# Cross-attention and mixture of experts on one core: values of the next chunk right behind its queries, in a PSUM bank of their own

## The chip, the cores and the metric

One core of a Trainium2 chip runs the whole program. The metric is the device time of one execution in microseconds (us), the median of several runs. Five engines work side by side, each through a queue of its own in program order, and wait for each other at semaphores: TensorE (PE, matrix products), VectorE (DVE), ScalarE (ACT), GpSimd (POOL), and SyncE (SP), which starts the transfers.

## The reference

There are 32 sequences of 64 tokens, 256 features each, 16 heads of 16. A cross-attention block (queries from the normalised tokens, keys and values from a second input) and a block of eight experts with two chosen per token follow each other. Cut to what matters here:

```
q, k, v = proj(layernorm(x), Wq, bq), proj(ctx, Wk, bk), proj(ctx, Wv, bv)
scores  = clip(q @ k.T / 4, -50, 50), masked to -50 where attention_mask is 0
ctx     = softmax(scores) @ v
delta   = layernorm(rs * (ctx @ Wo.T + bo)) * gamma + beta
x = x + delta
x = x + experts(layernorm(x))      # gate, top 2 of 8, plus a shared expert
```

## The kernel before

The 2048 tokens are cut into eight chunks of 256 (`NCH`), four sequences (`BPC`) in a chunk. `attend(c)` exists on PE, ACT and DVE (and POOL) and does chunk c of the attention while it prepares chunk c + 1. Then `mix(g)` does the experts for four groups of 512 tokens. The order of each engine is written out by hand; there is no scheduler.

In `attend(c)` PE makes the scores of the first two sequences (`scores(c, 0)`), keys and queries of the next chunk, the scores of the other two sequences, then the weighted sums (`weigh`, one for each sequence), the output projection of the chunk before, the values of the next chunk, the last two weighted sums, the denominators, and transposes the normalised tokens of chunk c + 2 (`transpose_h`). Keys, queries and values of chunks 2 and later are products of split numbers, high and low parts, three products for each; those of chunks 0 and 1 are plain fp32.

ACT takes results out of PSUM: `take_q` places the queries (`qbd`), `take_k` the keys (`kt_sb`), `take_v` the values (`vbd`), `take_ht` the transposed tokens (`ht_hi`). It also makes the exponentials (`exp(c, b)`, `e_sb`), the normalised tokens (`h_sb`) and a scaling of the delta (`y_sb`).

DVE clips the exponentials (`cap(c, b)`, `p_sb`), rounds the second input (`round_ctx`, `ctx_hi`), takes the output projection (`take_delta`, `y_sb`) with its statistics (`sto`, `mvo`), divides (`divide`: `dent`, `rec`, `ctxn`) and makes the low part of the next tokens (`rest_of_ht`, `ht_lo`), which the queries need. In chunks 3 to 7 it also finishes the first block for an older chunk, in 1 and 2 it reads statistics and rounds weights.

POOL makes the low parts of the second input (`ctx_lo`) and of some weights, and small coefficients.

PSUM has eight banks: one for transposes (`b_t`), one each for queries and keys, two for scores, one for the weighted sums, one for the denominators and one for the output projection (`b_o`). Values go to the bank of the queries once these are taken:

```
pe.wait_ge(qt_ready, c)          # values(c), for c > 0
```

The trace shows names and shapes: `bank` is any of the single banks, `bank_s` the two of the scores, and L263 is the line of every matrix product of the attention.

Of the kernel before, what the change touches and what calls it, by code (L numbers as in the profile page):

```python
# [6 lines left out]
B, S, H = 32, 64, 256  # L7
NH, HD = 16, 16
# [3 lines left out]
P = 128  # L12
KT = H // P
CH = 256
NCH = TOK // CH
# [24 lines left out]
C_BQ, C_BK, C_BV, C_BD, C_BS, C_RS = 0, KT, 2 * KT, 3 * KT, 3 * KT + PM, 3 * KT + PM + 1  # L40
# [3 lines left out]
def xattn_moe(nc, x, ctx_t, mask_t, wq, wk, wv, wo, rows_bgb,  # L44
              wdn, wsg, wup, w5, ident_d, sel_d, out):
    f32, f32r, bf16 = mybir.dt.float32, mybir.dt.float32r, mybir.dt.bfloat16
    ALU = mybir.AluOpType
# [3 lines left out]
    with es:  # L51
# [3 lines left out]
        def sem(name):  # L55
# [86 lines left out]
        b_rows = es.enter_context(nc.psum_tensor("bank_s", [P, 1024], f32))  # L142
        high = [es.enter_context(nc.psum_tensor(f"bank{n}", [P, 512], f32)) for n in range(5, 8)]
        banks = [*low, b_rows[:, 0:512], b_rows[:, 512:1024], *high]
        b_t, b_q, b_k, b_s, b_pv, b_den, b_o = (banks[0], banks[1], banks[2], banks[3:5], banks[5],
                                                banks[6], banks[7])
        b_q0 = (banks[6], banks[5])
        b_k0 = (b_k, b_o)
        b_sg, b_gt, b_d, b_bc = banks[1], banks[2], banks[3:5], banks[5:7]

        b_bc_of = [(*b_bc, *b_d)] * (NG - 1) + [(*b_bc, b_sg, b_gt)]
# [109 lines left out]
        def _(pe):  # L261
            def matmul(o, w, m, first=True, last=True):
                return nc.tensor.matmul(o, w, m, start=first, stop=last)  # L263
# [35 lines left out]
                    project_parts(b_k, wk_hi, wk_lo, ctx_hi[:, c % 2], ctx_lo[:, c % 2], k_psum)  # L299

            def queries(c):
                pe.wait_ge(vbd_ready, c)
                if c == 1:
                    pe.wait_ge(ht_ready, 2)
                    project(b_q, wq_sb, ht_sb, q_psum)
                else:
                    pe.wait_ge(ht_lo_ready, c - 1)
                    project_parts(b_q, wq_hi, wq_lo, ht_hi, ht_lo, q_psum)
# [18 lines left out]
            def values(c, groups=range(BPC // 2)):  # L327

                if c:
                    pe.wait_ge(qt_ready, c)  # L330
                hi, lo, n = ctx_hi[:, c % 2], ctx_lo[:, c % 2], c % 2
                for g in groups:
                    o, keys_of = b_q[:, g * H:(g + 1) * H], slice(g * P, (g + 1) * P)
                    for k in range(KT):
                        if c < 2:
                            done = matmul(o, ctx_sb[:, n, k, keys_of], wv_sb[:, k, :], k == 0, k == KT - 1)
                        else:
                            matmul(o, hi[:, k, keys_of], wv_hi[:, k, :], k == 0, False)
                            matmul(o, hi[:, k, keys_of], wv_lo[:, k, :], False, False)
                            done = matmul(o, lo[:, k, keys_of], wv_hi[:, k, :], False, k == KT - 1)  # L340
                if groups[-1] == BPC // 2 - 1:
                    done.then_inc(v_psum, 1)
# [27 lines left out]

            def project_out(c):
                pe.wait_ge(ctxn_ready, c + 1)
                if c:
                    pe.wait_ge(t_ready, c)
                else:
                    pe.wait_ge(bias_ready, 1)
                for t in range(TPC):
                    for k in range(KT):
                        done = matmul(b_o[:, t * H:(t + 1) * H], ctxn[:, k, t * P:(t + 1) * P],
                                      wo_sb[:, k, :], k == 0, k == KT - 1)  # L380
                done.then_inc(o_psum, 1)

            def attend(c):
                nxt = c < NCH - 1
                if c:
                    pe.wait_ge(qt_ready, c)
                    pe.wait_ge(kt_ready, c)
                else:
                    pe.wait_ge(q0_ready, 2)
                    pe.wait_ge(k0_ready, 2)  # L390
                scores(c, 0)
                if c == 0:
                    transpose_h(1)
                    pe.wait_ge(attn_w_in, 16 * 2)
                    bias_through_wo()
                    queries(1)
                elif nxt:
                    keys(c + 1)
                    queries(c + 1)
                else:  # L400
                    transpose_h2(0)
                    transpose_h2(1)
                scores(c, 2)
                pe.wait_ge(vbd_ready, c + 1)
                weigh(c, 0)
                weigh(c, 1)
                if c:
                    project_out(c - 1)
                if nxt:
                    if c == 1:  # L410
                        pe.wait_ge(w_hi_ready, 3)
                        pe.wait_ge(w_rest, 1)
                    values(c + 1)
                else:
                    shared_and_gates(0)
                weigh(c, 2)
                weigh(c, 3)
                denominators(c)
                if c + 2 < NCH:
                    transpose_h(c + 2)  # L420
                elif not nxt:
                    logits_to_tokens(0)

            def bias_through_wo():

                for k in range(KT):
                    done = matmul(b_o[:, 0:H], vec_sb[:, C_BV + k:C_BV + k + 1].broadcast_to([P, P]),
                                  wo_sb[:, k, :], k == 0, k == KT - 1)
                done.then_inc(bias_psum, 1)

# [147 lines left out]
        def _(act):  # L578
# [24 lines left out]
            def take_q(c, slot):  # L603
                act.wait_ge(q_psum, c)
                for hf in range(KT):
                    done = place_q(c, slot, hf, b_q[:, hf * CH:(hf + 1) * CH])
                done.then_inc(qt_ready, 1)
# [15 lines left out]
            def take_v(c, rows=range(2)):  # L623
                act.wait_ge(v_psum, c + 1)
                to = vbd[:, c % 2].rearrange("p (g n) q r d -> p n r g q d", n=2)
                src = b_q[:, :].rearrange("p (g r q d) -> p r g q d", g=2, r=2, d=HD)
                for n in rows:
                    for par in range(2):
                        done = nc.scalar.activation(to[S * par:S * par + S, n, par],  # L629
                                                    src[S * n:S * n + S, par], ACT.Copy)  # L630
                if rows[-1] == 1:
                    done.then_inc(vbd_ready, 1)
# [9 lines left out]
            def attend(c):  # L642
                nxt = c < NCH - 1
                exp(c, 0)
                if c == 0:
                    take_ht(1)
                exp(c, 1)
                if not nxt:
                    take_h2t(0)
                    take_h2t(1)  # L650
                if 0 < c < NCH - 2:
                    normalise(c + 2)
                elif c == NCH - 2:
                    normalise2(0)
                    normalise2(1)
                if nxt:
                    take_q(c + 1, (c + 1) % 2)
                exp(c, 2)
                exp(c, 3)
                if c == 0:  # L660
                    normalise(2)
                    take_k(1)
                    take_ht(2)
                    take_v(1)
                elif nxt:
                    take_k(c + 1)
                    take_v(c + 1)
                else:
                    normalise2(2)
                    normalise2(3)  # L670
                    take_logits(0)
                    scale_delta(5)
                if 1 < c < NCH - 1:
                    scale_delta(c - 2)
                if 0 < c < NCH - 2:
                    take_ht(c + 2)
# [103 lines left out]
        def _(dve):  # L780
            V = nc.vector
# [54 lines left out]
            def take_delta(c):  # L836
                dve.wait_ge(o_psum, c + 1)
                V.tensor_tensor(chunk(y_sb, c).rearrange("p (t d) -> p t d", d=H),
                                b_o[:, :].rearrange("p (t d) -> p t d", d=H),
                                wobv_sb[:, :].unsqueeze(1).broadcast_to([P, TPC, H]),  # L840
                                ALU.add).then_inc(t_ready, 1)

# [43 lines left out]
            def attend(c):  # L886
                last = c == NCH - 1
                if c and not last:
                    rest_of_ht(c + 1)
                cap(c, 0)  # L890
                if c == 0:
                    round_projection(wk_hi, wk_sb)
                cap(c, 1)
                if c == 0:
                    round_projection(wq_hi, wq_sb)
                    rest_of_projection(1, wk_hi, wk_lo, wk_sb)
                    rest_of_projection(2, wq_hi, wq_lo, wq_sb)
                    bias_of_out()
                    round_projection(wv_hi, wv_sb)
                    round_ctx(2)  # L900
                if last:
# [25 lines left out]

            def bias_of_out():
                dve.wait_ge(bias_psum, 1)
                V.tensor_tensor(wobv_sb[:, :], b_o[:, 0:H], bo_sb, ALU.add).then_inc(bias_ready, 1)  # L930

            def split_h2t(c):

# [367 lines left out]
```

## Time and profile before

| | us |
|---|---|
| median of 3 runs | 172.72 |
| lowest, highest | 171.88, 172.91 |
| profiled execution, its time | 172.51 |
| its span | 170.7 |
| PE busy in the span | 164.6 |
| DVE, ACT, POOL busy | 132.6, 121.1, 66.5 |

The span is what the trace covers; the time of the profiled execution has 1.8 us more around it. A product's time in the trace includes its way through a pipeline, so that successive products overlap: what one costs is the distance from its start to the next one's.

### The profile page before, as it was taken

The numbers are of one execution on the slowest core, as the hardware profiler recorded it, in microseconds if no ns is written. First come the engines' busy times: TensorE is split into PE (matmuls) and PEld (weight loads), VectorE is DVE, ScalarE is ACT, GpSimd is POOL, SyncE is SP. The second block draws the span as 40 slices with busy tenths as digits, with TensorE's granted clock in tenths as the row PEclk, the third lists the DMA queues.
The fourth block names the chain that finished last, engine by engine and source line by source line (L and its number), as shares of the span: only waits on it lengthen the run. The fifth ranks groups of instructions, "written<-read, shape, count | busy, mean of one in ns | idle before, by whom it ended". The sixth has DMA issues, their size and how long they took to land.

```text
span 170.7 us, 4371 instructions
## 1 busy us (share of the span) xinstructions
PE 164.6 (96%) x1696; PEld 137.3 (80%) x1696; DVE 132.6 (78%) x381; ACT 121.1 (71%) x237; POOL 66.5 (39%) x124
## 2 busy tenths in 40 slices
PE   7999999999999999999999899999999999999992
PEld 5887769879798798787997768769877986896891
DVE  0849769879798798787966998999899852984643
ACT  3087689977989979979999975759687547805700
POOL 2353560774873846828346426054033200020000
PEclk9999999999999999999999999999999999999999
DMA  5979440020010200000000000000020030003003
GB/s 171 383 249 365 165 132 4 2 65 0 8 59 4 61 4 0 0 4 4 2 4 0 6 0 0 0 4 0 23 102 0 4 109 13 0 4 123 0 0 123
DMA packets 7133, 9.37 MB, mean 55 GB/s; under 512 B 625, under 2 KB 5194, under 8 KB 7114
## 3 DMA queue, kind: packets, MB, share of 16 engines
q1 hardware_dynamic: 6826, 8.58, 14.7%
q10 hardware_dynamic: 288, 0.52, 1.0%
q8 instruction: 13, 0.21, 0.5%
q14 instruction: 6, 0.05, 0.1%
HBM read 7.01 MB, written 2.10 MB: 53 GB/s over the span
## 4 chain that ended last, share of the span: by engine, by line
PE 80%; DVE 13%; ACT 2%; issue 2%; POOL 1%; POOLq 0%
PE bank L263 42%; PE bank_s L263 17%; PE bank L508 14%; PE bank L499 3%; DVE p_sb L815 3%; PE bank L273 3%; DVE h2t_lo L936 1%; PE bank L441 1%; DVE ctxn L830 1%; DVE y_sb L861 1%; DVE ctxn L834 1%; DVE sto L846 1%; ACT qbd L599 1%; DVE y_sb L858 1%; DVE st L866 1%
## 5 line engine op out<-in xcount | busy, mean ns | idle before, releaser
L815 DVE TENSOR_SCALAR p_sb<-e_sb,e_cap 128x512 f32<-128x512 f32 x32 | 20.0, 646 | 4.5 <-ACT e_sb L639 4.4
L716 ACT ACTIVATE g_sb<-bank_s,const_sb 128x512 f32<-128x512 f32 x16 | 11.0, 686 | 14.2 <-PE bank_s L263 14.1
L263 PE MATMUL bank_s<-qbd,kt_sb 64*128 64x128 f32 x256 | 18.6, 285 | 0.3 <-ACT e_sb L639 0.3
L639 ACT ACTIVATE e_sb<-bank_s 128x512 f32<-128x512 f32 x32 | 17.6, 604 | 1.7 <-PE bank_s L263 1.6
L599 ACT ACTIVATE qbd<-bank,bq_place,const_sb 128x256 f32<-128x256 f32 x30 | 14.5, 563 | 6.0 <-PE bank L263 5.9
L611 ACT ACTIVATE kt_sb<-bank,bk_par,const_sb 128x256 f32<-128x256 f32 x30 | 14.8, 602 | 5.2 <-PE bank L263 5.2
L263 PEld LDWEIGHTS bank_s<-qbd,kt_sb 64*128 64x128 f32 x256 | 15.5, 187 | 3.4 <-issue 2.1
L508 PE MATMUL bank<-wup_hi,gc_hi 128*128 128x256 f32 x64 | 15.8, 287 | 0.2 <-ACT gc_hi L721 0.2
L263 PE MATMUL bank<-wo_sb,ctxn 128*128 128x256 f32 x64 | 15.8, 390 | 0.0
L508 PE MATMUL bank<-wup_lo,gc_hi 128*128 128x256 f32 x64 | 15.2, 279 | 0.0
L1153 POOL TENSOR_SCALAR ve<-mv 128x2 f32<-128x2 f32 x8 | 1.5, 191 | 33.3 <-DVE mv L872 33.3
L629 ACT ACTIVATE vbd<-bank 64x256 f32<-64x256 f32 x32 | 12.1, 378 | 2.4 <-PE bank L263 2.1
L263 PE MATMUL bank_s<-h2t_hi,wdn_hi 128*128 128x512 f32 x32 | 13.2, 412 | 0.0
L263 PEld LDWEIGHTS bank<-wo_sb,ctxn 128*128 128x128 f32 x64 | 11.6, 189 | 2.0
L263 PE MATMUL bank_s<-h2t_lo,wdn_hi 128*128 128x512 f32 x32 | 12.6, 393 | 0.0
L263 PE MATMUL bank_s<-h2t_hi,wdn_lo 128*128 128x512 f32 x32 | 12.6, 392 | 0.0
L1207 POOL TENSOR_TENSOR e<-base_e,dl 128x4 f32<-128x4 f32 x4 | 4.0, 1006 | 21.5 <-DVE dl L948 21.5
L508 PEld LDWEIGHTS bank<-wup_hi,gc_hi 128*128 128x128 f32 x64 | 12.0, 188 | 0.4 <-ACT gc_hi L721 0.3
L721 ACT ACTIVATE gc_hi<-g_sb 128x512 fp32r<-128x512 f32 x16 | 9.8, 630 | 3.6 <-DVE g_sb L998 3.6
L508 PEld LDWEIGHTS bank<-wup_lo,gc_hi 128*128 128x128 f32 x64 | 12.0, 188 | 0.0
L998 DVE TENSOR_TENSOR g_sb<-g_sb,bank 128x512 f32<-128x512 f32 x10 | 6.4, 678 | 7.0 <-PE bank_s L263 3.1
L263 PE MATMUL bank<-p_sb,vbd 128*32 128x64 f32 x512 | 10.9, 222 | 0.5 <-DVE p_sb L815 0.5
(159 smaller groups left out, 463.8 us busy)
## 6 DMA issues: line engine op xcount, KB each, us to landing
ctx_sb<-in_ctx_t SPq DMA_DIRECT2D x8, 256.0 KB, 2.9
out_y<-y_sb SPq DMA_DIRECT2D x8, 256.0 KB, 2.2
x_sb<-in_x SPq DMA_DIRECT2D x1, 1024.0 KB, 5.8
x_sb<-in_x SPq DMA_DIRECT2D x2, 256.0 KB, 4.3
x_sb<-in_x SPq DMA_DIRECT2D x1, 512.0 KB, 6.4
wdn_sb<-in_wdn SPq DMA_DIRECT2D x1, 512.0 KB
wup_sb<-in_wup SPq DMA_DIRECT2D x1, 512.0 KB
bgb_sb<-in_rows_bgb SPq DMA_DIRECT2D x1, 384.0 KB, 5.5
```

The source lines that it names most:

```text
L263: return nc.tensor.matmul(o, w, m, start=first, stop=last)
L273: done = nc.tensor.transpose(b_t[:, o:o + P], h_sb[:, t, k * P:(k + 1) * P], ident)
L499: nc.tensor.matmul(b_u[half][:, t * H:(t + 1) * H], hs_sb[0:ONES + 1, g % 2, tok:tok + P], w5_sb[:, :], start=t == 0, stop=False, skip_gro ...
L508: return nc.tensor.matmul(o, w, m, start=False, stop=last, skip_group_check=True)
L599: done = nc.scalar.activation(qbd[:, slot, hf, j, :], src, ACT.Identity, bias=bq_place[:, hf, j:j + 1], scale=place[:, j:j + 1])
L611: done = nc.scalar.activation(kt_sb[:, hf, :, par, :], src.rearrange("p (b s) -> p b s", s=S), ACT.Identity, bias=bk_par[:, hf, par:par + ...
L629: done = nc.scalar.activation(to[S * par:S * par + S, n, par], src[S * n:S * n + S, par], ACT.Copy)
L639: nc.scalar.activation(e_sb[:, b % 2, :].rearrange("p (h r q) -> p r h q", h=KT, r=2), src[:, b % 2], ACT.Exp, scale=SCORE_SCALE).then_inc ...
L716: nc.scalar.activation(g_sb[:, m, :], b_d[m % 2][:, :], ACT.Gelu, bias=vec_sb[:, C_BD + m:C_BD + m + 1]).then_inc(g_ready, 1)
L721: nc.scalar.activation(gc_hi[:, m, :], g_sb[:, m, :], ACT.Copy).then_inc(gc_hi_ready, 1)
L815: V.tensor_scalar(p_sb[:, b, :, :, :].rearrange("p h j s -> p (h j s)"), e_sb[:, b % 2, :], e_cap[:, bass.ds(c * BPC + b, 1)], E_LO, ALU.m ...
L998: V.tensor_tensor(g_sb[:, m, :], g_sb[:, m, :], b_bc_of[g][m][:, :], ALU.mult).then_inc(gc_ready, 1)
```

## The change

The values get the bank that the output projection had (`b_v`), and PE makes them right behind the queries. The output projection of chunks 0 to 5 goes to the bank of the queries, which wait for the delta of three chunks earlier; that of chunks 6 and 7 stays in its bank, which is free of values then. ACT takes the values ahead of the second half's exponentials (chunk 0: ahead of `take_ht`). The product of the bias with the output weights moves into the new bank too, and DVE takes it at the start of chunk 0.

```diff
-        b_t, b_q, b_k, b_s, b_pv, b_den, b_o = (banks[0], banks[1], banks[2], banks[3:5], banks[5],
+        b_t, b_q, b_k, b_s, b_pv, b_den, b_v = (banks[0], banks[1], banks[2], banks[3:5], banks[5],
                                                 banks[6], banks[7])
+        b_o_of = (b_q,) * (NCH - 2) + (b_v,) * 2
         b_q0 = (banks[6], banks[5])
-        b_k0 = (b_k, b_o)
+        b_k0 = (b_k, b_q)
...
             def queries(c):
-                pe.wait_ge(vbd_ready, c)
+                if c > 2:
+                    pe.wait_ge(t_ready, c - 2)
...
             def values(c, groups=range(BPC // 2)):
 
                 if c:
-                    pe.wait_ge(qt_ready, c)
+                    pe.wait_ge(vbd_ready, c)
+                if c == 1:
+                    pe.wait_ge(bias_ready, 1)
...
-                    o, keys_of = b_q[:, g * H:(g + 1) * H], slice(g * P, (g + 1) * P)
+                    o, keys_of = b_v[:, g * H:(g + 1) * H], slice(g * P, (g + 1) * P)
...
             def project_out(c):
                 pe.wait_ge(ctxn_ready, c + 1)
-                if c:
+                if c < NCH - 2:
+                    pe.wait_ge(qt_ready, c + 2)
+                else:
                     pe.wait_ge(t_ready, c)
-                else:
-                    pe.wait_ge(bias_ready, 1)
...
                     bias_through_wo()
                     queries(1)
+                    values(1)
                 elif nxt:
                     keys(c + 1)
                     queries(c + 1)
+                    if c == 1:
+                        pe.wait_ge(w_hi_ready, 3)
+                        pe.wait_ge(w_rest, 1)
+                    values(c + 1)
...
-                if nxt:
-                    if c == 1:
-                        pe.wait_ge(w_hi_ready, 3)
-                        pe.wait_ge(w_rest, 1)
-                    values(c + 1)
-                else:
+                if not nxt:
                     shared_and_gates(0)
...
                 if nxt:
                     take_q(c + 1, (c + 1) % 2)
+                if 0 < c and nxt:
+                    take_v(c + 1)
                 exp(c, 2)
                 exp(c, 3)
                 if c == 0:
                     normalise(2)
                     take_k(1)
+                    take_v(1)
                     take_ht(2)
-                    take_v(1)
                 elif nxt:
                     take_k(c + 1)
-                    take_v(c + 1)
...
                 if c and not last:
                     rest_of_ht(c + 1)
+                if c == 0:
+                    bias_of_out()
                 cap(c, 0)
```

On ACT, chunk 2 stands in the queue before as follows (two exponentials, the normalised tokens, `take_q`, two exponentials, `take_k`, `take_v`, scaled delta, `take_ht`):

```order
L639 ACTIVATE e_sb<-bank_s 128x2x2x128 x2
L583 ACTIVATE h_sb<-x_sb,nmr,rstd 128x256 x2
L599 ACTIVATE qbd<-bank,bq_place,const_sb 128x256 x4
L639 ACTIVATE e_sb<-bank_s 128x2x2x128 x2
L611 ACTIVATE kt_sb<-bank,bk_par,const_sb 128x4x64 x4
L629 ACTIVATE vbd<-bank 64x2x8x16 x4
L682 ACTIVATE y_sb<-y_sb,nmc_d,coef_d 128x256 x2
L593 ACTIVATE ht_hi<-bank 128x512
```

The same place on ACT in the changed kernel, whose lines are some five further down:

```order
L644 ACTIVATE e_sb<-bank_s 128x2x2x128 x2
L588 ACTIVATE h_sb<-x_sb,nmr,rstd 128x256 x2
L604 ACTIVATE qbd<-bank,bq_place,const_sb 128x256 x4
L634 ACTIVATE vbd<-bank 64x2x8x16 x4
L644 ACTIVATE e_sb<-bank_s 128x2x2x128 x2
L616 ACTIVATE kt_sb<-bank,bk_par,const_sb 128x4x64 x4
L688 ACTIVATE y_sb<-y_sb,nmc_d,coef_d 128x256 x2
L598 ACTIVATE ht_hi<-bank 128x512
```

The four instructions of `take_v` went from behind `take_k` to between `take_q` and the second pair of exponentials.

On PE, chunk 0 stands before as follows (scores, transposes, bias, queries of chunk 1, scores, two weighted sums, values of chunk 1, two weighted sums, denominators, transposes):

```order
L263 MATMUL bank_s<-qbd,kt_sb 128x128 x8
L273 MATMUL bank<-const_sb,h_sb 128x128 x4
L263 MATMUL bank<-wo_sb,const_sb 128x256 x2
L263 MATMUL bank<-ht_sb,wq_sb 128x256 x4
L263 MATMUL bank_s<-qbd,kt_sb 128x128 x8
L263 MATMUL bank<-p_sb,vbd 32x64 x16
L263 MATMUL bank<-wv_sb,ctx_sb 128x256 x4
L263 MATMUL bank<-p_sb,vbd 32x64 x16
L263 MATMUL bank<-p_sb,ones_bd 32x256 x8
L273 MATMUL bank<-const_sb,h_sb 128x128 x4
```

The same chunk on PE in the changed kernel:

```order
L264 MATMUL bank_s<-qbd,kt_sb 128x128 x8
L274 MATMUL bank<-const_sb,h_sb 128x128 x4
L264 MATMUL bank<-wo_sb,const_sb 128x256 x2
L264 MATMUL bank<-ht_sb,wq_sb 128x256 x4
L264 MATMUL bank<-wv_sb,ctx_sb 128x256 x4
L264 MATMUL bank_s<-qbd,kt_sb 128x128 x8
L264 MATMUL bank<-p_sb,vbd 32x64 x32
L264 MATMUL bank<-p_sb,ones_bd 32x256 x8
L274 MATMUL bank<-const_sb,h_sb 128x128 x4
```

The values went from the middle of the weighted sums to the place between the queries and the second scores.

## Rows read from the trace of the kernel before

**Rows 1.** The page: busy time, share of the span and instructions, by engine.

```profile
PE 164.6 (96%) x1696; PEld 137.3 (80%) x1696; DVE 132.6 (78%) x381; ACT 121.1 (71%) x237; POOL 66.5 (39%) x124
```

**Rows 2.** Waits, 58 to 82 us: who waited for whom, us, times, longest.

```profile
DVE dent L821 <- PE bank L263: 3.2, 3, 1.1
```

**Rows 3.** Timeline of PE, chunks 4 and 5: start, us, what, count.

```profile
61.19 0.36 PE L263 MATMUL bank<-ht_hi,wq_hi 128*128 128x256 f32 x1
61.38 0.28 PE L263 MATMUL bank<-ht_lo,wq_hi 128*128 128x256 f32 x1
...
64.47 1.99 PE L263 MATMUL bank<-wo_sb,ctxn 128*128 128x256 f32 x8
66.11 0.47 PE L263 MATMUL bank<-wv_hi,ctx_hi 128*128 128x256 f32 x1
66.42 0.28 PE L263 MATMUL bank<-wv_lo,ctx_hi 128*128 128x256 f32 x1
...
67.61 0.28 PE L263 MATMUL bank<-wv_hi,ctx_lo 128*128 128x256 f32 x1
67.82 0.65 PE L263 MATMUL bank<-p_sb,vbd 128*32 128x64 f32 x32
...
72.46 0.35 PE L263 MATMUL bank<-ht_hi,wq_hi 128*128 128x256 f32 x1
```

**Rows 4.** Timeline of ACT, chunk 4; in brackets idle time before and its releaser.

```profile
62.90 1.93 ACT L599 ACTIVATE qbd<-bank,bq_place,const_sb 128x256 f32<-128x256 f32 x4 [1.01 <-PE bank L263]
64.71 1.10 ACT L639 ACTIVATE e_sb<-bank_s 128x512 f32<-128x512 f32 x2
65.67 1.97 ACT L611 ACTIVATE kt_sb<-bank,bk_par,const_sb 128x256 f32<-128x256 f32 x4
67.93 1.55 ACT L629 ACTIVATE vbd<-bank 64x256 f32<-64x256 f32 x4 [0.30 <-PE bank L263]
69.50 1.09 ACT L682 ACTIVATE y_sb<-y_sb,nmc_d,coef_d 128x256 f32<-128x256 f32 x2
70.62 0.60 ACT L593 ACTIVATE ht_hi<-bank 128x512 fp32r<-128x512 f32 x1
```

**Rows 5.** Timeline of DVE, chunk 4.

```profile
65.36 0.97 DVE L815 TENSOR_SCALAR p_sb<-e_sb,e_cap 128x512 f32<-128x512 f32 x2 [0.43 <-ACT e_sb L639]
66.25 0.42 DVE L802 CAST ctx_hi<-ctx_sb 128x512 fp32r<-128x512 f32 x1
...
68.09 0.25 DVE L851 BATCH_NORM_AGGREGATE mvo<-sto 128x2 f32<-128x6 f32 x2
69.41 0.45 DVE L821 STREAM_TRANSPOSE dent<-bank 128x256 f32<-128x256 f32 x1 [1.07 <-PE bank L263]
...
71.63 0.68 DVE L795 TENSOR_TENSOR ht_lo<-bank,ht_hi 128x512 fp32r<-128x512 f32 x1
```

**Rows 6.** Timeline of all engines, chunk 0 and the start of chunk 1.

```profile
16.46 1.96 PE L263 MATMUL bank<-ht_sb,wq_sb 128*128 128x256 f32 x8
18.36 1.16 PE L263 MATMUL bank_s<-qbd,kt_sb 64*128 64x128 f32 x16
20.27 1.09 ACT L639 ACTIVATE e_sb<-bank_s 128x512 f32<-128x512 f32 x2
21.36 1.34 POOL L1168 TENSOR_TENSOR wv_lo<-wv_sb,wv_hi 128x512 fp32r<-128x512 f32 x1
21.48 1.49 DVE L815 TENSOR_SCALAR p_sb<-e_sb,e_cap 128x512 f32<-128x512 f32 x1
22.21 1.95 ACT L611 ACTIVATE kt_sb<-bank,bk_par,const_sb 128x256 f32<-128x256 f32 x4
23.03 0.43 PE L263 MATMUL bank<-p_sb,vbd 128*32 128x64 f32 x16 [0.23 <-DVE p_sb L815]
...
27.47 0.33 PE L263 MATMUL bank<-ht_hi,wq_hi 128*128 128x256 f32 x1
```

**Rows 7.** Timeline of PE and DVE, queries of chunk 7 and its first clips.

```profile
83.71 0.36 PE L263 MATMUL bank<-ht_hi,wq_hi 128*128 128x256 f32 x1
...
94.13 1.89 DVE L815 TENSOR_SCALAR p_sb<-e_sb,e_cap 128x512 f32<-128x512 f32 x2
```

More of the change, by code:

```diff
@@ L372, in project_out @@
                 pe.wait_ge(ctxn_ready, c + 1)
-                if c:
+                if c < NCH - 2:
+                    pe.wait_ge(qt_ready, c + 2)
+                else:
                     pe.wait_ge(t_ready, c)
-                else:
-                    pe.wait_ge(bias_ready, 1)
                 for t in range(TPC):
                     for k in range(KT):
-                        done = matmul(b_o[:, t * H:(t + 1) * H], ctxn[:, k, t * P:(t + 1) * P],
+                        done = matmul(b_o_of[c][:, t * H:(t + 1) * H], ctxn[:, k, t * P:(t + 1) * P],
                                       wo_sb[:, k, :], k == 0, k == KT - 1)
@@ L424, in bias_through_wo @@
             def bias_through_wo():
+                pe.wait_ge(vbd_ready, 1)
                 for k in range(KT):
-                    done = matmul(b_o[:, 0:H], vec_sb[:, C_BV + k:C_BV + k + 1].broadcast_to([P, P]),
+                    done = matmul(b_v[:, 0:H], vec_sb[:, C_BV + k:C_BV + k + 1].broadcast_to([P, P]),
                                   wo_sb[:, k, :], k == 0, k == KT - 1)
@@ L625, in take_v @@
                 to = vbd[:, c % 2].rearrange("p (g n) q r d -> p n r g q d", n=2)
-                src = b_q[:, :].rearrange("p (g r q d) -> p r g q d", g=2, r=2, d=HD)
+                src = b_v[:, :].rearrange("p (g r q d) -> p r g q d", g=2, r=2, d=HD)
                 for n in rows:
@@ L838, in take_delta @@
                 V.tensor_tensor(chunk(y_sb, c).rearrange("p (t d) -> p t d", d=H),
-                                b_o[:, :].rearrange("p (t d) -> p t d", d=H),
+                                b_o_of[c][:, :].rearrange("p (t d) -> p t d", d=H),
                                 wobv_sb[:, :].unsqueeze(1).broadcast_to([P, TPC, H]),
@@ L897, in attend @@
                     rest_of_projection(2, wq_hi, wq_lo, wq_sb)
-                    bias_of_out()
                     round_projection(wv_hi, wv_sb)
@@ L929, in bias_of_out @@
                 dve.wait_ge(bias_psum, 1)
-                V.tensor_tensor(wobv_sb[:, :], b_o[:, 0:H], bo_sb, ALU.add).then_inc(bias_ready, 1)
+                V.tensor_tensor(wobv_sb[:, :], b_v[:, 0:H], bo_sb, ALU.add).then_inc(bias_ready, 1)
             def split_h2t(c):
```

## Prediction

> **What bounds the kernel now.** Read first the page's busy times: TensorE (PE) is busy 96% of the span [rows 1], and in the eight attention chunks it hardly waits. Then the waits of chunks 4 and 5: VectorE (DVE) is the one that waits for PE there, 1.1 us per chunk, ahead of `divide`, whose first instruction takes the denominators [rows 2]. So PE is the bound, but how closely the other two engines follow must be read before anything is put in front of them. The timelines of chunk 4 show it. PE starts the queries of the next chunk at 61.19 and those of the chunk after at 72.46, a period of 11.27 us [rows 3]; from 27.47 to 83.71, five periods, the mean is 11.25 [rows 3, 6, 7]. ScalarE (ACT) takes the queries at 62.90, has the exponentials of the second half at 64.71, the keys at 65.67 and the values only at 67.93 [rows 4]. DVE's clipping (`cap`) at 65.36 had waited 0.43 for the first of those exponentials, goes on without a gap to 68.34 (the end of the row at 68.09), waits 1.07 and divides at 69.41. Right behind the division stands `rest_of_ht`, which makes the low part of the next queries' input, 71.63 to 72.31 [rows 5]. PE wants that part at 72.46: the margin is 0.15 us.
>
> These instructions close a **loop** through three engines: queries on PE, `take_q`, `exp` 2 and 3 on ACT, `cap` 2 and 3, the rounding of the context, the delta and its statistics, `divide`, `rest_of_ht` on DVE, and the next queries. PE's own work sets the period as long as this loop is shorter than it; the 1.07 and the 0.15 are its slack.
>
> **What PE gains.** The twelve matmuls of a chunk's values now take 66.11 to 67.82, 1.71 us: their first step is 0.31, the others 0.119 each ((67.61 - 66.42) / 10), the way out 0.21 [rows 3]. Behind the queries they are a continuation of the same kind of matmul. The nearest row for that is the step from keys to queries, whose first step is 0.19 (61.19 to 61.38) [rows 3]: 0.19 + 11 x 0.119 = 1.50, while the 0.21 way out is paid once instead of twice. The gain is 0.21 us a chunk, bounded by 0 (if the output projection's step to the weighted sums costs what it saves) and 0.31. Chunks 2 to 7 make it six times, 1.3 us, if PE stays the bound.
>
> **What ACT's order costs.** `take_v`, four instructions, 1.57 us from 67.93 to the next row's 69.50, moves ahead of `exp` 2 and 3. Its data come 1.5 us behind the queries, during `take_q`, so it doesn't wait, but it doesn't hide either: the exponentials, the clips and everything on DVE behind them come 1.57 later after the queries. The scores they read don't cover it: those end some 1.50 + 1.16 + 0.1 behind the queries, `take_q` and `take_v` 1.81 + 1.57. The loop with it, from the rows of chunk 4:
> - queries start to `take_q`: 62.90 - 61.19 = 1.71;
> - `take_q`: 64.71 - 62.90 = 1.81; `take_v`: 1.57 [rows 4];
> - `exp` 2 to the end of `cap` 3, which is where the context's rounding starts: 66.25 - 64.71 = 1.54;
> - rounding, delta and statistics: 68.34 - 66.25 = 2.09; handing on, an estimate, 0.03;
> - `divide`: 71.63 - 69.41 = 2.22; `rest_of_ht`: 0.68 [rows 5];
> - to PE: 0.06, by the step from a clip's end at 22.97 (21.48 + 1.49) to a matmul that waited for it at 23.03 [rows 6].
>
> The sum is 11.71. Without `take_v`, and with the two margins 1.07 and 0.15 in place of the 0.03 and the 0.06, it gives back 11.27, so the terms are complete. The new loop is longer than the old period by 11.71 - 11.25 = 0.46, and PE's gain is lost in a wait of about 0.7 us ahead of the queries. Denominators don't come last any more: after `cap` 3 PE needs one weighted sum, the denominators and the way to DVE, about 1.4 us by the distances before, DVE 2.1 for its own queue. `take_ht` isn't last either: ACT has it at 1.81 + 1.57 + 0.96 + 1.97 + 1.12 + 0.60 = 8.03 after `take_q` starts [rows 4], DVE's division ends at 9.26. From queries(2) to queries(7) there are five loops: **+2.3**. Bounds: 11.55 if the handings-on vanish (+1.5), 11.95 if a conversion on DVE meets GpSimd (POOL) in half of the loops (+3.5).
>
> **The first chunk.** Values(1), four fp32 matmuls of two passes each, take about 1.64 (the output projection's eight passes, 64.47 to 66.11 [rows 3]) and push scores(0,2) from 18.36 to 20.00, its end to 21.16, `exp` 2 from 20.27 to 21.21: +0.94. `take_k` ends at 24.16 + 0.94 = 25.10, then `take_v` (1.57), which used to stand behind `take_ht`, and `take_ht` (0.60): 27.27. `rest_of_ht` and the way to PE (0.05 + 0.68 + 0.06) give 28.06 for queries(2) instead of 27.47: +0.59 [rows 4 to 6]. The other branch is DVE's. One clip took 1.49 here, beside a conversion on POOL from 21.36, where one takes 0.49 [rows 5, 6]. With one such clip the clips end at 21.86 + 0.49 + 1.49 = 23.84, DVE has the denominators about 1.4 later (67.82 to 69.41, less one of the two weighted sums), then 2.22 + 0.68 + 0.06: 28.2, **+0.7**, which I take; with two, +1.7. Moving `bias_of_out` ahead of the first clip makes DVE wait for the bias matmuls, which stand right before queries(1) at 16.46; what it delays there lies ahead of clips that now come 0.94 later anyway, and costs nothing unless that cover is gone.
>
> The Trainium skill ("SBUF — State Buffer", Who interferes with whom) says that a VectorE copy, cast or tensor-scalar in a two-port mode and a GpSimd instruction lock each other out for a whole instruction, by order of issue. The clip's 1.49 beside POOL's 1.34 fits a lock that was partly over. A full one would cost 1.34 + 0.49 = 1.83 by these rows, and the first chunk +1.0 instead of +0.7.
>
> **The other waits.** Queries no longer wait for `take_v` but for a delta taken two chunks earlier; values for a `take_v` of the chunk before; the output projection for `take_q`, which ends 1.8 us after the queries while PE still has values and scores ahead. All are long past; cost 0, covered by at least a microsecond of PE work, and up to that if it were gone. SP's loads of the context wait for its low part, which follows the rounding and so comes up to 1.6 later in a chunk, but two chunks ahead of its use.
>
> **The last chunk.** Behind queries(7) DVE reaches the first clip of chunk 7 after 1.71 + 1.81 + 1.57 + 1.54 + 1.73 (no rounding in chunk 6) + 0.03 + 2.22 = 10.61, where the trace has 94.13 - 83.71 = 10.42 [rows 7]: **+0.2**. Behind it both kernels do the same work, and I carry the delay to the end.
>
> **Sum.** 2.3 + 0.7 + 0.2 = 3.2 us. Against the profiled execution's 172.51 (span 170.7 and 1.8 around it) that is 175.7; that run lies 0.2 under the median of 172.72, which gives **175.9**.
>
> **Rivals.** (1) PE remains the bound: 172.72 - 1.3 = 171.4. It is on the other side, and it decides if the loop closes under 11.04, that is if `take_v` costs ACT less than 0.9 of its 1.57 ahead of the exponentials. For it: PE has 96%, and DVE and ACT have idle time each chunk. Against: that idle time is the 1.07 ahead of `divide`, and it is already counted. 8%. (2) DVE's late queue doesn't reach PE, and only the fourth weighted sum waits for `cap` 3: by the rows 1.71 + 1.81 + 1.57 + 1.10 + 0.6 = 6.8 after the queries' start, while PE, by 1.5 + 1.6 + 1.1 + 0.6 + 1.6 + 0.25 for queries, values, scores, two sums, output projection and a sum, is there at 6.65. That eats 0.15 of the 0.21: six times 0.06, and with the first chunk 172.72 + 0.7 - 0.4 = 173.0. For it: a small error in `divide` or the statistics would shift the loop toward it. Against: the margin of 0.15 at 72.46. 12%. (3) DVE's clips meet a conversion on POOL in every chunk, one in each loop at 1.49 instead of 0.49, where the rows show it once: 175.9 + 5 x (0.5 to 1.0), about 178 to 181. POOL's long conversions come behind the rounding, and clips 2 and 3 before it, which speaks against. 5%. (4) Values don't follow the queries at all, because PE waits for them: the waits above are past, under 1%; it would be another delay on top.
>
> **Chances and range.** The loop, 75%: 172.72 + 0.59 + 1.5 = 174.8 to 172.72 + 1.0 + 3.3 + 0.4 = 177.4. The range of 8 in 10 takes in rival 2 below: 172.9 to 177.3. A measurement of this kernel tells about 1% from no change, 171.0 to 174.4: slower by more 0.75, within 0.20 (rivals 1 and 2 and the loop's low edge), faster 0.05.
>
> **What would show it.** In the trace after: queries every 11.7 us from chunk 2 to 7; PE waiting 0.4 to 0.8 us ahead of the queries for DVE's `ht_lo`; DVE's wait for the denominators gone and a wait of about 2 us ahead of clip 2 for `exp` in its place; values 1.5 us; queries(2) at 28.0 to 28.5. A wait for denominators that is still there, or periods of 11.25 or less, would prove it wrong.

## The result, and the profile after

The changed kernel takes 178.37 us (median; 177.24 to 179.94), the kernel before 172.59 beside it: ratio 1.032 [1.028, 1.036], slower by some 5.8 us where 3.2 had been forecast, and outside the range. Two runs of this document, 179.94 here and 177.69 of the kernel with the values taken late, count as slow (over 1.5% above the fastest of their kernel): medians include them and ratios leave them out, and without 179.94 this kernel's median is 177.28, 4.7 over before and at the top edge of the range. The profiled execution took 177.24 us with a span of 175.4, 4.7 more than before.

A table first, to see in which stretch the time lies. Its figures are differences of starts in PE's timelines: from the span's start to scores(0,0), from there to queries(2), the five loops to queries(7), from there to the first expert product, and the rest of the span.

| profiled kernel | to scores(0,0) | to queries(2) | five loops | to the experts | rest |
|---|---|---|---|---|---|
| before | 13.93 | 13.54 | 56.24 | 30.72 | 56.3 |
| changed | 13.35 | 14.32 | 58.08 | 33.38 | 56.3 |
| changed, run again | 14.46 | 15.41 | 58.11 | 31.97 | 56.4 |

So there are three losses: 0.8 or 1.9 in the first chunk, 1.84 in the loops, 1.25 or 2.66 in the last chunk. The first column varies from profile to profile: no engine's order was changed there, and it goes from 13.4 to 14.5.

The page's line of busy times, against [rows 1]: PE's share has barely moved, which tells nothing of the 4.7 us. DVE is busy 4.6 longer, and nearly all of that is in its 32 clips, 24.5 us in all where they took 20.0.

```profile
PE 166.4 (95%) x1696; PEld 137.2 (78%) x1696; DVE 137.2 (78%) x381; ACT 120.5 (69%) x237; POOL 67.2 (38%) x124
```

**The loop.** Waits of the changed kernel, 59 to 83 us, against [rows 2]: DVE's wait for the denominators is gone, it waits for the exponentials instead, and PE waits for `ht_lo`.

```profile
DVE p_sb L821 <- ACT e_sb L644: 2.2, 2, 1.1
...
PE bank L264 <- DVE ht_lo L801: 0.4, 2, 0.2
```

PE's timeline of chunk 4, against [rows 3]:

```profile
62.48 0.36 PE L264 MATMUL bank<-ht_hi,wq_hi 128*128 128x256 f32 x1 [0.18 <-DVE ht_lo L801]
...
63.99 0.28 PE L264 MATMUL bank<-wv_hi,ctx_hi 128*128 128x256 f32 x1
...
65.53 1.16 PE L264 MATMUL bank_s<-qbd,kt_sb 64*128 64x128 f32 x16
...
67.20 1.99 PE L264 MATMUL bank<-wo_sb,ctxn 128*128 128x256 f32 x8
69.13 0.65 PE L264 MATMUL bank<-p_sb,vbd 128*32 128x64 f32 x32
...
74.12 0.36 PE L264 MATMUL bank<-ht_hi,wq_hi 128*128 128x256 f32 x1 [0.17 <-DVE ht_lo L801]
```

Queries to queries is 11.64 now. Values take 65.53 - 63.99 = 1.54, as forecast. But the output projection takes 69.13 - 67.20 = 1.93 to the weighted sums, where it took 1.64 to the values [rows 3].

ACT in the same chunk, against [rows 4]: the values' four copies stand between the queries and the exponentials.

```profile
64.19 1.93 ACT L604 ACTIVATE qbd<-bank,bq_place,const_sb 128x256 f32<-128x256 f32 x4 [1.42 <-PE bank L264]
66.00 1.54 ACT L634 ACTIVATE vbd<-bank 64x256 f32<-64x256 f32 x4
67.57 1.09 ACT L644 ACTIVATE e_sb<-bank_s 128x512 f32<-128x512 f32 x2
```

DVE, against [rows 5]: no wait any more between clip 2 and `ht_lo`.

```profile
68.20 0.97 DVE L821 TENSOR_SCALAR p_sb<-e_sb,e_cap 128x512 f32<-128x512 f32 x2 [1.13 <-ACT e_sb L644]
69.09 0.42 DVE L808 CAST ctx_hi<-ctx_sb 128x512 fp32r<-128x512 f32 x1
...
71.10 0.42 DVE L827 STREAM_TRANSPOSE dent<-bank 128x256 f32<-128x256 f32 x1
...
73.29 0.68 DVE L801 TENSOR_TENSOR ht_lo<-bank,ht_hi 128x512 fp32r<-128x512 f32 x1
```

The forecast loop, term by term: to `take_q` 1.71, `take_q` 1.81, `take_v` 1.57, to the rounding 1.52, to `divide` 2.01, `divide` 2.19, `ht_lo` and the way to PE 0.83; 11.64 where 11.71 was worked out.

**The first chunk.** DVE and POOL, against [rows 6]: the two clips and POOL's conversion of the value weights start 0.04 us apart.

```profile
21.28 1.90 DVE L821 TENSOR_SCALAR p_sb<-e_sb,e_cap 128x512 f32<-128x512 f32 x2 [1.45 <-ACT e_sb L644]
...
21.32 1.57 POOL L1175 TENSOR_TENSOR wv_lo<-wv_sb,wv_hi 128x512 fp32r<-128x512 f32 x1
```

**The last chunk.** Before, DVE waited 1.14 for the denominators of chunk 6, POOL's beta for chunks 6 and 7 began 94.13 - 92.89 = 1.24 ahead of the clips of chunk 7 [rows 7], and PE waited 0.30 ahead of the second weighted sum:

```profile
91.90 0.45 DVE L821 STREAM_TRANSPOSE dent<-bank 128x256 f32<-128x256 f32 x1 [1.14 <-PE bank L263]
...
92.89 2.84 POOL L1127 TENSOR_TENSOR x_sb<-x_sb,bgb_sb 128x512 f32<-128x512 f32 x2
...
96.07 0.43 PE L263 MATMUL bank<-p_sb,vbd 128*32 128x64 f32 x16 [0.30 <-DVE p_sb L815]
```

In the changed kernel that wait of DVE is gone, and the clips of chunk 7 begin 96.35 - 85.75 = 10.60 behind queries(7). With them begins POOL's beta, and two clips take 2.98, where before they took 1.89. PE waits 0.69 and 0.89 ahead of the first two sums.

```profile
96.35 2.98 DVE L821 TENSOR_SCALAR p_sb<-e_sb,e_cap 128x512 f32<-128x512 f32 x2
...
96.37 2.68 POOL L1134 TENSOR_TENSOR x_sb<-x_sb,bgb_sb 128x512 f32<-128x512 f32 x2
...
98.07 0.43 PE L264 MATMUL bank<-p_sb,vbd 128*32 128x64 f32 x16 [0.69 <-DVE p_sb L821]
...
99.39 0.43 PE L264 MATMUL bank<-p_sb,vbd 128*32 128x64 f32 x16 [0.89 <-DVE p_sb L821]
99.75 3.62 PE L264 MATMUL bank<-wo_sb,ctxn 128*128 128x256 f32 x8
```

The projection behind these two waits takes 3.06 (99.75 to a first shared product at 102.81). The windows of the same kernel tell why (the window's length, busy time of PE, PEld, DVE, ACT and POOL, then the granted clock): from 98 to 102, where PE waits, the mean granted clock is 0.74. In windows of 1 us it is 1.00 until 99, 0.98 in the next, 0.50 from 100 to 103, right behind the waits, and 1.00 again from 104 on (1.00 is TensorE's upper level, 2.4 GHz, and 0.50 its lower, 1.2).

```profile
94.00:98.00 4.00, 3.22 (x40) 2.67 (x40) 3.90 (x8) 2.77 (x6) 3.10 (x7) 1.00 0.00 0
98.00:102.00 4.00, 3.04 (x38) 2.38 (x39) 3.96 (x7) 3.15 (x6) 1.05 (x1) 0.74 0.03 6
102.00:106.00 4.00, 4.00 (x58) 2.47 (x56) 3.13 (x10) 1.13 (x3) 0.63 (x3) 0.83 0.00 0
```

### The profile page after: what moved, and what is told of

Same layout as the page of the kernel before. It is cut to its first block, busy times and chain, and to the rows that moved or that the text cites. A ratio compares the mean times of both kernels' runs of the same rounds, so it can differ in the third digit from the quotient of the medians.

```text
span 175.4 us, 4371 instructions
## 1 busy us (share of the span) xinstructions
PE 166.4 (95%) x1696; PEld 137.2 (78%) x1696; DVE 137.2 (78%) x381; ACT 120.5 (69%) x237; POOL 67.2 (38%) x124
## 4 chain that ended last, share of the span: by engine, by line
PE 63%; DVE 20%; ACT 12%; issue 5%
PE bank L264 27%; PE bank_s L264 15%; PE bank L513 13%; PE bank L504 4%; ACT vbd L634 4%; DVE p_sb L821 4%; ACT qbd L604 4%; DVE ctxn L836 2%; DVE ctxn L840 2%; DVE y_sb L844 2%; ACT e_sb L644 2%; DVE ht_lo L801 2%; DVE sto L852 2%; PE bank L446 1%; DVE rec L829 1%
## 5 line engine op out<-in xcount | busy, mean ns | idle before, releaser
L821 DVE TENSOR_SCALAR p_sb<-e_sb,e_cap 128x512 f32<-128x512 f32 x32 | 24.5, 786 | 10.5 <-ACT e_sb L644 10.4
L722 ACT ACTIVATE g_sb<-bank_s,const_sb 128x512 f32<-128x512 f32 x16 | 11.0, 686 | 14.4 <-PE bank_s L264 14.3
L604 ACT ACTIVATE qbd<-bank,bq_place,const_sb 128x256 f32<-128x256 f32 x30 | 14.5, 562 | 8.6 <-PE bank L264 8.6
L264 PE MATMUL bank<-wo_sb,ctxn 128*128 128x256 f32 x64 | 17.5, 421 | 0.0
L264 PEld LDWEIGHTS bank<-wo_sb,ctxn 128*128 128x128 f32 x64 | 12.5, 204 | 2.3
L264 PEld LDWEIGHTS bank<-p_sb,vbd 128*32 128x32 f32 x512 | 8.0, 109 | 7.1 <-issue 3.3
```

The costliest lines, as they stand in the source:

```text
L604: done = nc.scalar.activation(qbd[:, slot, hf, j, :], src, ACT.Identity, bias=bq_place[:, hf, j:j + 1], scale=place[:, j:j + 1])
L722: nc.scalar.activation(g_sb[:, m, :], b_d[m % 2][:, :], ACT.Gelu, bias=vec_sb[:, C_BD + m:C_BD + m + 1]).then_inc(g_ready, 1)
L821: V.tensor_scalar(p_sb[:, b, :, :, :].rearrange("p h j s -> p (h j s)"), e_sb[:, b % 2, :], e_cap[:, bass.ds(c * BPC + b, 1)], E_LO, ALU.m ...
```

## The experiments

The theory after the result: the loop through `take_v`, the clips and DVE's queue sets the period; meetings of clips with POOL's long instructions set the first and the last chunk. The rival: PE's new order, and what it does to the clock, makes the loss. All kernels ran beside the kernel before (172.4 us). PE's stretches as in the table above:

| profiled kernel | to queries(2) | five loops | to the experts | median us | ratio to before |
|---|---|---|---|---|---|
| changed, run again | 15.41 | 58.11 | 31.97 | 177.41 | 1.028 [1.020, 1.035] |
| values taken late | 14.32 | 57.10 | 32.00 | 176.15 | 1.020 [1.012, 1.029] |
| statistics later | 14.30 | 58.76 | 33.35 | 179.05 | 1.043 [1.037, 1.048] |
| statistics later, POOL in order | 14.30 | 56.28 | 31.97 | 174.95 | 1.017 [1.011, 1.023] |
| low part behind the clips | 13.99 | 58.12 | 33.39 | 176.46 | 1.023 [1.020, 1.026] |
| beta a chunk earlier | 15.40 | 58.12 | 29.86 | 175.83 | 1.020 [1.015, 1.026] |
| PE filled | 14.31 | 58.06 | 32.14 | 177.78 | 1.033 [1.028, 1.038] |
| before, two repairs | 13.10 | 56.25 | 29.93 | 171.09 | 0.993 [0.991, 0.995] |
| PE's order, first try | 12.93 | 57.74 | 30.36 | 172.76 | 1.002 [1.001, 1.004] |
| PE's order, repaired | 12.93 | 56.27 | 30.20 | 171.43 | 0.994 [0.992, 0.997] |
| change, all repairs | 14.00 | 56.36 | 29.87 | 172.61 | 1.000 [0.998, 1.002] |

### The same kernel again

> The changed kernel itself, once more, as the base for the others and because its four executions lie in two groups (177.2 and 177.3, 179.5 and 179.9). Theory: three costs make up its loss. The loop through ACT and DVE has a period of 11.6 us (about 2.0 over five chunks), the first chunk costs 0.65, and the last chunk about 2.9, of which 1.2 are clips that DVE makes while POOL adds beta, and 1.7 a granted clock of 0.86 in that stage. Expected 177 to 180. Rival: the last chunk's cost is an accident of one execution; then this run's last stage shows a clock of 1.00.

177.41 (176.1 to 178.49). Timeline of DVE and POOL in chunk 0, and the clips' own line (ns: shortest, median, longest):

```profile
22.39 3.00 DVE L821 TENSOR_SCALAR p_sb<-e_sb,e_cap 128x512 f32<-128x512 f32 x2 [1.45 <-ACT e_sb L644]
...
22.44 1.26 POOL L1175 TENSOR_TENSOR wv_lo<-wv_sb,wv_hi 128x512 fp32r<-128x512 f32 x1
```

```profile
L821 DVE TENSOR_SCALAR p_sb<-e_sb,e_cap x2: 1487/1540/1594, 22.4 to 23.9; 128x512 f32<-128x512 f32 x2
```

The starts stand 0.05 apart, about as in the profile above, but here both clips take 1.5 or 1.6 instead of 0.5, one beside the conversion and one beside POOL's next instruction; there one did. That is 15.41 against 14.32 to queries(2). Of the seven profiles on record that have this meeting, all with starts 0.04 to 0.06 apart, five show one stretched clip and 14.3, two show both and 15.4. The last chunk has the same waits of PE and a clock of 1.00 in the windows:

```profile
98.00:102.00 4.00, 2.28 (x52) 1.63 (x50) 4.00 (x4) 2.32 (x5) 2.99 (x4) 1.00 0.00 0
102.00:106.00 4.00, 4.00 (x58) 2.90 (x58) 3.97 (x9) 2.80 (x7) 0.00 (x0) 1.00 0.03 6
```

So 31.97 - 30.72 = 1.25 of the last chunk is there at a full clock: 2.98 - 1.89 = 1.09 for the longer clips and 0.16 for their later start (10.58 behind queries(7) in this profile, 10.42 before). The other 33.38 - 31.97 = 1.4 is the clock, and by the rival's sign, a clock of 1.00 in this run, that part belongs to single executions.

### The loop: values taken late

```diff
@@ ScalarE, attend(c)
-                if 0 < c and nxt:
-                    take_v(c + 1)
                 exp(c, 2)
...
                     take_k(c + 1)
+                    take_v(c + 1)
```

> Only ACT's order in chunks 1 to 6 goes back: take_v stands behind take_k again. PE's order and the banks stay as changed. Theory (ACT's order makes the loop longer than PE's period): queries every 11.05 us, PE waits for nothing ahead of them, DVE waits for the denominators again, and the last chunk keeps its clock; 172.6 + 0.65 for the first chunk - 1.3 for six joined value blocks = 172.0 (171.3 to 172.9). Rival (PE's new order and the shared banks cost the time, by their waits): the time stays above 176 and the period at 11.6.

176.15. Missed by 4: the period is 11.43, not 11.05. DVE's and PE's timelines of chunk 4 show a second loop:

```profile
67.24 1.99 PE L264 MATMUL bank<-wo_sb,ctxn 128*128 128x256 f32 x8
69.17 0.65 PE L264 MATMUL bank<-p_sb,vbd 128*32 128x64 f32 x32
...
69.27 0.69 DVE L843 TENSOR_TENSOR y_sb<-bank,wobv_sb 128x512 f32<-128x512 f32 x1 [0.56 <-PE bank L264]
```

With the values ahead of it the output projection ends 69.17 - 62.54 = 6.63 behind the queries, and DVE's `take_delta` waits 0.56 for it, with the statistics, `divide` and `ht_lo` behind it. The end was at 66.11 - 61.19 = 4.92 before [rows 3]. Two loops share DVE's queue; ACT's order lengthens one, PE's order the other. Without ACT's part the five loops would still lose 57.10 - 56.24 = 0.86 of their 1.84.

### The loop: the delta's statistics out of DVE's queue

```diff
@@ VectorE, attend(c)
                     rest_of_ht(c + 1)
+                if 1 < c < NCH - 1:
+                    delta_stats(c - 2)
...
-                if c:
+                if c > NCH - 3:
                     delta_stats(c - 1)
```

> Base: the changed kernel, 177.4 us, queries every 11.63. DVE's statistics of the delta (some 0.95 us) go behind the next chunk's rest_of_ht for chunks 2 to 6, out of the queue between clip 3 and divide. Theory (the loop through take_v, the clips and DVE's queue sets the period): that loop closes near 10.7 to 11.0 and PE sets the period again, at 11.27 to 11.33; five loops give back 1.5 to 1.8, so 175.6 to 175.9. Rival (PE's own new order sets 11.63): the period stays 11.63 and the time 177.4.

179.05, where 175.6 to 175.9 had been expected: the period is 11.85, and all four runs had a granted clock of 0.981 to 0.990. DVE and POOL in chunk 4:

```profile
68.61 1.27 POOL L1184 TENSOR_TENSOR wup_lo<-wup_sb,wup_hi 128x512 fp32r<-128x512 f32 x1
...
68.90 1.66 DVE L821 TENSOR_SCALAR p_sb<-e_sb,e_cap 128x512 f32<-128x512 f32 x2 [1.76 <-ACT e_sb L644]
```

POOL waits for these statistics before its beta and its weight conversion, so both came later and onto clips 2 and 3, which lie in the loop: 1.66 instead of 0.97. The one loop in which no statistics stood, queries(2) to queries(3), had fallen from 11.55 to 11.22. The next kernel therefore also moves POOL's step:

```diff
@@ GpSimd, attend(c), behind the weight conversions
+                if 1 < c < NCH - 1:
+                    coef_delta(c - 2)
...
-                if c:
+                if c > NCH - 3:
                     coef_delta(c - 1)
```

> The changed kernel with the delta's statistics behind rest_of_ht as in the run that became slower, and POOL's coefficients of that delta behind its beta and its weight conversion, so that those two stay at the chunk's start. Base: the changed kernel, 177.4 us, period 11.63. Theory (DVE's queue between clip 3 and divide makes the loop, and the run before lost it only to POOL's conversion on clips 2 and 3): clips 2 and 3 take about 0.5 each, the period is 11.2 to 11.3, 175.4 to 175.8 where the clock does not fall in the last chunk, 1.2 more where it does. Rival (something besides POOL keeps the loop at 11.6 or more): 177.4 or more.

174.95, in two pairs: 174.32 and 174.38 at a granted clock of 0.997 and 0.998, 175.52 and 176.28 at 0.987 and 0.989, both under what had been expected (175.4 to 175.8, and 1.2 more where the clock falls). DVE in chunk 4:

```profile
67.38 0.98 DVE L821 TENSOR_SCALAR p_sb<-e_sb,e_cap 128x512 f32<-128x512 f32 x2 [1.75 <-ACT e_sb L644]
...
69.88 0.45 DVE L827 STREAM_TRANSPOSE dent<-bank 128x256 f32<-128x256 f32 x1 [0.59 <-PE bank L264]
```

The clips are short, the denominators come last again, and the period is 11.27 with PE's and ACT's new orders in place. The theory of the loop holds: the changed orders cost time through DVE's queue. The rival, that PE's own work in its new order sets 11.63, falls.

### The first chunk

```diff
@@ GpSimd, attend(0)
                     rest_of_ctx(2)
+                    pool.wait_ge(p_ready, BPC)
                     rest_of_projection(1, wv_hi, wv_lo, wv_sb)
```

> Base: the changed kernel. POOL's low part of the value weights waits in chunk 0 until the four clips are done. Theory (which of the two starts first, DVE's clip (0,2) or POOL's wv_lo, decides 1.1 us of the first chunk): no clip of chunk 0 is stretched, queries(2) come 14.1 to 14.3 behind scores(0,0) and never 15.4, and the times lie closer together, 176.2 to 177.2. Rival (the take of the values ahead of the transposed input on ACT decides): 14.3 or 15.4 as before, and times 177.2 to 178.5.

176.46, inside the expected 176.2 to 177.2 (three runs at 175.82 to 176.5, and 177.65 where the clock fell, which is the profiled one). DVE in chunk 0:

```profile
21.99 0.97 DVE L821 TENSOR_SCALAR p_sb<-e_sb,e_cap 128x512 f32<-128x512 f32 x2 [1.45 <-ACT e_sb L644]
...
27.32 0.69 DVE L801 TENSOR_TENSOR ht_lo<-bank,ht_hi 128x512 fp32r<-128x512 f32 x1 [0.62 <-ACT ht_hi L598]
```

No clip is stretched, queries(2) come 13.99 behind scores(0,0), just under the expected 14.1 to 14.3, and what is late now is ACT's `take_ht`, the branch priced at +0.59 in the prediction: 13.99 - 13.54 = 0.45.

### The last chunk

```diff
@@ GpSimd, attend(c)
-                else:
+                elif c < NCH - 1:
                     add_beta(c - 1)
+                if c == NCH - 2:
+                    add_beta(c)
+                    add_beta(c + 1)
...
-                if c == NCH - 1:
-                    add_beta(c)
```

> The changed kernel, with POOL adding beta to chunks 6 and 7 one chunk earlier, so that DVE's first two clips of chunk 7 have no conversion of POOL beside them. Theory: these clips take 0.5 us each instead of 1.5, the second weighted sum of chunk 7 comes 1.8 earlier, PE has no long gap there and the granted clock stays 1.00, which gives back 1.7 more: 177.3 - 3.4 = 173.9. Rival (the clock falls because of the loop's waits in every chunk): the clips get shorter but the last stage's clock stays below 1; 175.5. Second rival (the clips are long for another reason): no change, 177 to 180.

175.83, where the expectation said 173.9 on a base of 177.3. The last chunk did what was expected: 29.86 instead of 33.38, or of 31.97 at a clock of 1.00. The rest of the miss lies ahead of it in this profile, 15.40 for 14.32 in the first chunk and 14.20 for 13.35 up to scores(0,0). DVE's clips and PE in chunk 7:

```profile
98.30 0.87 DVE L821 TENSOR_SCALAR p_sb<-e_sb,e_cap 128x512 f32<-128x512 f32 x2
...
99.26 0.65 PE L264 MATMUL bank<-p_sb,vbd 128*32 128x64 f32 x32
99.85 1.99 PE L264 MATMUL bank<-wo_sb,ctxn 128*128 128x256 f32 x8
```

Both sums run as one and PE has no wait ahead of them. The next kernel left the clips as they were and put two products whose results nobody reads ahead of each of the two sums, to fill PE's waits:

```diff
@@ TensorE, attend(c)
+                if not nxt:
+                    pe.wait_ge(t_ready, c - 1)
+                    for n in range(2):
+                        matmul(b_q[:, 0:CH], wq_sb[:, 0, 0:P], wq_sb[:, 0, :])
                 weigh(c, 0)
+                if not nxt:
+                    for n in range(2):
+                        matmul(b_q[:, 0:CH], wq_sb[:, 0, 0:P], wq_sb[:, 0, :])
                 weigh(c, 1)
```

> The changed kernel with two fp32 products that nobody reads ahead of each of the first two weighted sums of chunk 7, into the bank of the queries, where PE would wait for the clips. Four products of 0.41 us are added and nothing is left out. Theory (the clock fell because PE stood still there): the output projection behind it takes 1.65 instead of 3.06, the stage's granted clock is 1.00; 177.3 - 1.7 = 175.6. Rival (the clock falls for the waits before, or by the time): no gain, 177 to 180.

177.78, no gain. The profiled clock was 1.00, but so it was in the unfilled kernel's second profile, and one of the four runs fell to 0.99 all the same: inconclusive on the clock.

### What stays of the change, and a faster kernel

> The kernel before, with two of its POOL steps moved: beta of chunks 6 and 7 is added a chunk earlier, and the low part of the value weights waits for the clips of chunk 0. No change in PE's, ACT's or DVE's order. Theory (the clips of chunks 0 and 7 each lose about 1 us to POOL in this kernel too): 172.4 - 0.9 - 0.3 to 1.0 = 170.5 to 171.2, with clips of 0.5 us or less in both places. Rival (something else is late right behind the clips): 172.0 to 172.6.

171.09 (171.04 to 171.11), as expected. It is the kernel before with the edits of the first and the last chunk above. DVE's clips in chunks 0 and 7:

```profile
20.67 1.05 DVE L815 TENSOR_SCALAR p_sb<-e_sb,e_cap 128x512 f32<-128x512 f32 x2 [1.05 <-ACT e_sb L639]
...
93.46 0.87 DVE L815 TENSOR_SCALAR p_sb<-e_sb,e_cap 128x512 f32<-128x512 f32 x2
```

Against 1.49 for one [rows 6] and 1.89 for two [rows 7]: the meetings cost the kernel before 0.44 and 0.79 us too.

> What stays of the change alone: values right behind the queries on PE in chunks 1 to 6, their own bank, output projection in the queries' bank. ACT takes the values at the old place, chunk 0 is in the old order, the delta's statistics go behind rest_of_ht, and the two POOL steps are moved as in the other kernel of this group. Theory (the joined block saves 0.21 a chunk, and the projection's step to the weighted sums costs 0.29): the period is 11.3, 0.05 to 0.1 over the kernel before, so 0.3 to 0.6 slower than the kernel before with the two repairs, 171.0 to 171.7. Rival (the 0.21 is a net gain once nothing waits): period 11.04, 1.3 faster than that kernel, 169.3 to 169.9.

172.76, outside the theory's 171.0 to 171.7: loops of 11.19, 12.01, 11.22, 11.78 and 11.54. This kernel had the moved statistics without POOL's order: clips 2 and 3 take 1.96 to 2.46 again, and in the two longest loops PE waits 0.20 and 0.31 for them. With POOL in order:

> The kernel with PE's order alone (values behind queries, taken at the old place, old first chunk, two POOL steps moved, statistics later), POOL's coefficients behind its conversion as in the other kernel of this group. Base: the kernel before with the two POOL steps moved, 171.09. Theory (the join saves 0.21, the projection's step to the weighted sums takes 0.29 less what else shortens; the undisturbed loops of the first try were 11.19 and 11.22 against 11.25): period 11.2, 170.8 to 171.3, no gain that can be measured. Rival (the join is worth 0.2 a chunk): 169.9 or less.

171.43 (170.89 to 171.96), 0.1 over the theory's 170.8 to 171.3: its interval overlaps that of 171.09, and the rival's gain of 0.2 a chunk is not there. PE's timeline of a chunk without a wait:

```profile
60.66 0.33 PE L264 MATMUL bank<-ht_hi,wq_hi 128*128 128x256 f32 x1
...
62.13 0.28 PE L264 MATMUL bank<-wv_hi,ctx_hi 128*128 128x256 f32 x1
...
63.66 1.16 PE L264 MATMUL bank_s<-qbd,kt_sb 64*128 64x128 f32 x16
...
65.34 1.99 PE L264 MATMUL bank<-wo_sb,ctxn 128*128 128x256 f32 x8
67.26 0.65 PE L264 MATMUL bank<-p_sb,vbd 128*32 128x64 f32 x32
...
71.92 0.33 PE L264 MATMUL bank<-ht_hi,wq_hi 128*128 128x256 f32 x1
```

Queries and values take 3.00, before 1.61 + 1.71 = 3.32; the projection takes 1.92, before 1.64. Saved 0.32, spent 0.28; the period is 11.26 against 11.27 [rows 3].

> The whole change (values also taken early on ACT, first chunk as changed) with the four repairs: beta a chunk earlier, low part of the value weights behind the clips, statistics later, POOL's coefficients behind its conversion. Base 171.09. Theory (each of the change's losses is one of these meetings or the loop, and only the first chunk's take of the values ahead of the transposed input and the last chunk's late start stay): period 11.2 to 11.3, 0.6 and 0.2 more than the base, 171.8 to 172.3. Rival (the early take of the values costs on its own): 173.5 or more.

172.61 (171.52 to 172.89), 0.3 over the expectation, its profiled run at 172.13. The loops are 11.24 to 11.33, so the early take of the values costs nothing by itself once the statistics are out of the way; the first chunk keeps 14.00 - 13.10 = 0.9. The last chunk's 29.87 is no more than the 29.93 of the kernel before with two repairs, though its clips start later: with short clips no cost of the late start shows. Why the runs spread over 1.4 us was not followed.

## Why the prediction was wrong

The direction and the mechanism of the loop were right, the size of the whole was not. By its own steps:

- **The loop, +2.3: the mechanism was right, the size 0.5 too large.** Measured 58.08 - 56.24 = 1.84, inside its bounds of 1.5 to 3.5; the terms close at 11.64, and taking the statistics out of it brings back 11.27. The denominators no longer came last, as said. Off in detail: PE's wait ahead of the queries was to be 0.4 to 0.8. The row's bracket says 0.18, and by starts it is 0.36: keys to queries take 1.87 for 1.51 before. That is nearly all of the 0.39 by which the period grew, since PE's own work had not become 0.21 shorter; DVE's wait for the exponentials is 1.13, not 2, since clips 0 and 1 ahead of it take 2.43 beside POOL.
- **What PE gains, 0.21 a chunk: the value failed, the lower bound held.** The prediction named the way out, the projection's step to the weighted sums, and took 0.21 nevertheless. It costs 0.28 of 0.32. In the forecast case this moved no number of the sum, but rival 1 (171.4) had no ground: PE's period with the join is 11.27, not 11.04.
- **The loop's neighbour was not seen.** PE's order also makes `take_delta` wait for the projection (11.43 without ACT's part). It was hidden behind the longer loop, and it leaves rivals 1 and 2, by which the loop costs nothing, without ground.
- **The first chunk, +0.7: half right.** One stretched clip gave 0.78, two gave 1.87 where the text had 1.7. The prediction priced both outcomes and took one stretched clip as a property of the kernel, though clip and conversion start within 0.06 us of each other and both occur. That the first profile had the one it took is in part luck.
- **The last chunk, +0.2: the step that failed.** The start of the clips was right to 0.01 (10.60 for 10.61). "Behind it both kernels do the same work" was not: [rows 7] show the two clips at 1.89 where a pair takes 0.97 in [rows 5], so they already met POOL, and POOL's beta follows the delta's statistics, behind which DVE now goes on through `divide` to the clips without a pause. Clips and beta then start together, both clips are stretched, and the step costs 1.25 instead of 0.2 by the kernel run again. Moving beta takes 2.1 off, which includes the 0.79 that the meeting cost before. The clock added 1.4 in the profiled run, a term that the prediction did not have.

For the profiled run the stretches close: 0.78 + 1.84 + 2.66, less 0.58 ahead of scores(0,0), is 4.70, the whole difference of the spans. The outcomes seen, 1.84 + (0.78 or 1.87) + 1.25, give 3.9 to 5.0, and 5.3 to 6.4 where the clock falls by as much as here. The runs at 179.45 and 179.94 lie 6.9 and 7.4 over the median before; they have no trace, and what else they lost stays open.

The prediction weighed the Trainium skill ("SBUF — State Buffer", Who interferes with whom), by which VectorE in a two-port mode and GpSimd block each other for a whole instruction, and whoever issues first goes first. The traces agree with a block, not to its full price: in the kernel run again the first clip (22.39 + 1.59) ends at 23.98, 0.28 behind the end of POOL's conversion at 23.70, where a clip that began only then would take its whole 0.49. So a blocked clip cost 1.0 to 1.1 more in that chunk, and the 1.83 that the prediction worked out for a full lock did not occur there. Of the order they show less: DVE's record starts 0.04 to 0.06 ahead of POOL's in both outcomes, so the starts don't tell who was first.

## What to carry to other kernels

When a step moves and an engine loses a wait, follow what that wait had kept apart: here DVE's wait for the denominators had kept POOL's beta 1.2 us ahead of the clips. Two long instructions of VectorE and GpSimd that start as close together as here, 0.04 to 0.06 us, should be entered as both outcomes, not as the one that the profile happens to show. And what a joined block of matmuls saves is known only with the step out of the block that now stands in its old place: here 0.32 saved and 0.28 spent.

## What was not expected of the hardware

**The clock falls in some runs only.** Of six kernels with stretched clips in chunk 7, one of them measured twice, 14 of 28 runs had a mean granted clock of 0.990 or less over the span; of the others 1 of 77 (before 0 of 39, beta a chunk earlier 1 of 4, the rest 0 of 34). In the three profiles in which it fell (changed, low part behind the clips, statistics later) the low windows stand right behind PE's waits of chunk 7; the changed kernel run again had the same waits of 0.69 and 0.89 and kept 1.00. The price is 1.1 to 2.0 us by the four runs of one kernel (174.32 and 174.38 against 175.52 and 176.28), in which the first chunk's two outcomes may play a part, and 1.2 to 1.8 where the low part waits for the clips and those cannot differ (177.65 against 175.82 to 176.5). What decides between the two was not settled.

**A projection's cost depends on what follows.** The same eight passes take 1.64 us up to the values' first product and 1.92 to 1.93 up to the 32-column sums, in each kernel with PE's new order wherever the sums don't wait for clips. Up to the gates' products of chunk 7 they take 1.64 or 1.65 again, at a clock of 1.00. What in the step makes it was not tried.
